# Routing of the tokens taken out of a stage of its own, in a four-layer kernel on one core

## What was changed

The third stage and its barrier are removed. The gate weight, its split, the constants of the recurrence, the comparison mask and the selection matrix are made in the first stage. The first six pieces of expert weights are loaded at the start of the attention stage (six slots instead of five). Logits are now made with the tokens as the stationary operand, 128 tokens by 8 experts at a time, six small matmuls for a tile, so that nothing has to be turned before the softmax. Eight tiles (token groups 0 and 3) are routed in 13 parts behind the attention's last chunks; the other eight (groups 1 and 2) get their logits at the start of the fourth stage and are routed in 13 parts beside its steps. The fourth stage converts the blocks 0, 1 and 2 of expert weights at its start, and each later block three steps' worth ahead instead of four.

```diff
-SLOTS = 5
-AHEAD = 4
+SLOTS = 6
+AHEAD = 3
...
+        def logits_of(pe, bank, us):
+
+            for k_, u in enumerate(us):
+                sl = slice(tiles_in_order[u] * P, (tiles_in_order[u] + 1) * P)
+                n = 0
+                for k in range(KD):
+                    for a, w in ((lT_hi, gw_[0]), (lT_hi, gw_[1]), (lT_lo, gw_[0])):
+                        mm = pe.matmul(bank[:, (u % N8) * NE:(u % N8 + 1) * NE], a[:, k, sl], w[:, k, :], start=(n == 0), stop=(n == 5))
+                        n += 1
+            return mm
...
+        def route(dve, ch, bank, half, part):
+
+            a, b = cmp_
+            pairs_ = S[:].rearrange("p t (g e) -> p t g e", e=2)
+            logits = bank[:, 0:N8 * NE].rearrange("p (t e) -> p t e", e=NE)
...
+            if part == 0:
+                if half is not None:
+                    dve.wait_ge(sem("logits"), half + 1)
+                step(dve.tensor_reduce(lone[:, 0], logits, AX.X, ALU.max))
+                dve.tensor_tensor(S[:], logits, over(lone[:, 0]), ALU.subtract).then_inc(sem("l_less"), 1)
+            elif part == 1:
+                dve.wait_ge(sem("l_exped"), 1)
+                step(dve.tensor_reduce(lone[:, 0], S[:], AX.X, ALU.add))
+                step(dve.reciprocal(lone[:, 1], lone[:, 0]))
+                step(dve.tensor_tensor(S[:], S[:], over(lone[:, 1]), ALU.mult))
+                ch.inc(dve.tensor_reduce(G[:, 0], pairs_, AX.X, ALU.max))
+            elif part in (2, 6, 7):
+                src, n = (G[:, 0], 4) if part == 2 else (M[:], NE)
+                other, mine = sides(src, n)
+                ch.wait()
+                if part != 7:
+                    ch.inc(dve.tensor_tensor(a[:, :, 0:n, 0:n], other, mine, ALU.is_gt))
+                if part != 6:
+                    ch.inc(dve.tensor_tensor(b[:, :, 0:n, 0:n], other, mine, ALU.is_equal))
+            elif part in (3, 8):
+                n = 4 if part == 3 else NE
+                ch.wait()
+                ch.inc(dve.tensor_tensor(b[:, :, 0:n, 0:n], b[:, :, 0:n, 0:n], tri[:, 0:n, 0:n].unsqueeze(1).to_broadcast([P, N8, n, n]), ALU.mult))
+            elif part in (4, 9):
+                n = 4 if part == 4 else NE
+                ch.wait()
+                ch.inc(dve.tensor_tensor(a[:, :, 0:n, 0:n], a[:, :, 0:n, 0:n], b[:, :, 0:n, 0:n], ALU.add))
+            elif part in (5, 10):
+                n, dst = (4, G[:, 1]) if part == 5 else (NE, R[:])
+                ch.wait()
+                step(dve.tensor_reduce(dst, a[:, :, 0:n, 0:n], AX.X, ALU.add))
+                step(dve.tensor_scalar(dst, dst, 1.5, None, ALU.is_lt))
+                if part == 5:
+                    ch.inc(dve.tensor_tensor(M[:].rearrange("p t (g e) -> p t g e", e=2), pairs_,
+                                             G[:, 1].unsqueeze(3).to_broadcast([P, N8, 4, 2]), ALU.mult))
+            elif part == 11:
+                ch.wait()
+                step(dve.tensor_tensor(M[:], M[:], R[:], ALU.mult))
+                step(dve.tensor_copy(w3[:, :, 0:NE], M[:]))
+                ch.inc(dve.tensor_tensor(M[:], M[:], w3[:, :, 0:NE], ALU.subtract))
+            else:
+                ch.wait()
+                step(dve.tensor_copy(w3[:, :, NE:2 * NE], M[:]))
+                step(dve.tensor_tensor(M[:], M[:], w3[:, :, NE:2 * NE], ALU.subtract))
+                dve.tensor_copy(w3[:, :, 2 * NE:3 * NE], M[:]).then_inc(sem("l_split"), 1)
+
+        def less_exp(act, half):
+            act.wait_ge(sem("l_less"), half + 1)
+            act.activation(S[:], S[:], ACT.Exp).then_inc(sem("l_exped"), 1)
+
+        def turn_routes(pe, bank, half):
...
+                    if s in (1, 2, 3, 4, 5, 6):
+                        plan.append(("constants", s - 1))
...
+                        sp.dma_start(gwr[:], gw).then_inc(sem("gw_in"), 16)
+                        sp.dma_start(lb[:], l_b).then_inc(sem("gates_in"), 16)
+                        sp.dma_start(lam[:], l_lam).then_inc(sem("gates_in"), 16)
...
+                        sp.dma_start(self32, sel).then_inc(sem("sel_in"), 16)
...
+                left = [("logits", u) for u in range(N8)]
                 while state["behind"] < n_chunks:
                     one_behind()
+                    plan += left[:2]
+                    left = left[2:]
                 for k in range(LAG):
                     values_planned(n_chunks - LAG + k)
-                while later or sums_due:
+                    plan += left[:2]
+                    left = left[2:]
+                assert not left
+                parts = [("route", part) for part in range(N_PARTS)]
+                while later or sums_due or parts:
                     if sums_due and ("o_turn", (sums_due[0], 1)) in plan:
                         sum_heads()
                     pass_steps()
+                    if parts:
+                        plan.append(parts.pop(0))
...
+                        def logits(u):
+                            if u == 0:
+                                pe.wait_ge(sem("exped"), n_chunks - 3)
+                                pe.wait_ge(sem("t_hi"), t_index["x_turn", N8 - 1] + 1)
+                                pe.wait_ge(sem("t_lo"), t_index["x_turn", N8 - 1] + 1)
+                            m = logits_of(pe, pS[n_chunks % 4], [u])
+                            if u == N8 - 1:
+                                m.then_inc(sem("logits"), 1)
...
+                        for n, piece in enumerate(expert_sources[:SLOTS]):
+                            sp.dma_start(slot_of(raw, (piece,), n), piece).then_inc(sem("first_in"), 16)
+                        sp.wait_ge(sem("first_in"), 16 * SLOTS)
...
-                @block.scalar
-                def _(act):
-                    act.wait_ge(sem("gw_in"), 16)
-                    act.activation(gw_[0][:], gwr[:], ACT.Copy).then_inc(sem("gw_hi"), 1)
-                    act.wait_ge(sem("lambda_out"), 1)
-                    act.activation(z[:, 0, :], z[:, 1, :], ACT.Exp, scale=-1.0).then_inc(sem("exp_lambda"), 1)
-                    for n in range(3 * AHEAD):
-                        piece_hi(act, raw, expert_pieces, n)
-                        if n % 3 != 2 or n // 3 >= NB:
-                            continue
-                        tb = n // 3
-                        act.wait_ge(sem("logits"), tb + 1)
-                        act.activation(lgT[:, tb * BT:(tb + 1) * BT], pg[tb % 2][0:NE, :], ACT.Copy).then_inc(sem("logits_out"), 1)
-                    act.wait_ge(sem("logits_less"), 1)
-                    act.activation(S[:], S[:], ACT.Exp).then_inc(sem("router_exp"), 1)
-                    for b in range(2):
-                        act.wait_ge(sem("routes_turned"), b + 1)
-                        act.activation(wT[:, b * 1024:(b + 1) * 1024], pw[b][0:3 * NE, :], ACT.Copy).then_inc(sem("routes_out"), 1)
...
-                    pe.wait_ge(sem("gw_lo"), 1)
-                    for tb in range(NB):
-                        if tb >= 2:
-                            pe.wait_ge(sem("logits_out"), tb - 1)
-                        q = 0
-                        for k in range(KD):
-                            for i, j in ((0, 0), (0, 1), (1, 0)):
-                                mm = pe.matmul(pg[tb % 2][:], gw_[i][:, k, :], xT[j][:, k, tb * BT:(tb + 1) * BT], start=(q == 0), stop=(q == 5))
-                                q += 1
-                        mm.then_inc(sem("logits"), 1)
-                    pe.wait_ge(sem("logits_out"), NB)
-                    for t in range(NT):
-                        mm = pe.transpose(pr_[:, t * NE:(t + 1) * NE], lgT[:, t * P:(t + 1) * P], ident[0:NE, 0:NE])
-                    mm.then_inc(sem("logits_turned"), 1)
-                    pe.wait_ge(sem("routes_split"), 1)
-                    for b in range(2):
-                        for t in range(8):
-                            mm = pe.transpose(pw[b][0:3 * NE, t * P:(t + 1) * P], w3[:, 8 * b + t, :], identb[:])
-                        mm.then_inc(sem("routes_turned"), 1)
...
-                    ranks(R[:], M[:], NE)
-                    step(dve.tensor_scalar(R[:], R[:], 1.5, None, ALU.is_lt))
-                    step(dve.tensor_tensor(M[:], M[:], R[:], ALU.mult))
...
+            for part in range(N_PARTS):
+                at_slot(1 + 3 * part // 2, "route", part)
+            at_slot(3 + 3 * (N_PARTS - 1) // 2, "route_turn", 1)
             for m in range(NFQ):
                 at_slot(2 * (NMOE - NFM + m) + 2, "pieces", ("q", m))
-            plan = [("up", 0), ("up", 1), ("gate", 0), ("split", 0), ("gate", 1)] + [step for slot in slots for step in slot]
+            plan = [("pieces", 0), ("logits", 1), ("route_turn", 0), ("up", 0), ("pieces", 1), ("up", 1), ("gate", 0), ("split", 0), ("gate", 1),
+                    ("pieces", 2)] + [step for slot in slots for step in slot]
...
+                        if kind == "moe" and tb == 0:
                             pe.wait_ge(sem("w_lo"), piece_no[m] + 3)
```

(161 more changed lines are left out.)

124 lines of the change are left out of this document (14 added, 110 removed).

## The program it belongs to

```python
x = x + _layernorm(attention(_layernorm(x)))            # 16 heads
h = _layernorm(x)
logits = h @ gate_weight.T                              # 2048 x 8
scores = softmax(logits)
group_scores = scores.reshape(T, 4, 2).max(-1)          # keep 2 groups of 4, then 2 experts
masked = where(expert is in a kept group, scores, 0)
wmat = masked, with all but its 2 largest of 8 set to 0
e = (silu(h @ gate_w[n].T) * (h @ up_w[n].T)) @ down_w[n].T      # 8 experts n, 176 wide
shared = silu(h @ sh_gate_w.T) * (h @ sh_up_w.T) @ sh_down_w.T   # 352 wide
x = x + _layernorm(sum_n wmat[:, n] * e[n] + shared)
x = x + _layernorm(gated linear recurrence(_layernorm(x)))
x = x + _layernorm(quantized gated feed-forward(_layernorm(x)))
```

## The kernel as it stood

| | us |
|---|---|
| time, median of 3 runs (lowest, highest) | 1697.91 (1697.68, 1703.39) |
| the profiled execution's own time | 1701.13 |
| its span in the profile | 1699.4 |
| TensorE matmul busy | 1560.8 (92%) |
| VectorE busy | 1182.0 (70%) |
| ScalarE busy | 1020.6 (60%) |
| GpSimd busy | 306.5 (18%) |

### Its profile

How to read it: one execution, slowest core, us unless ns; L and a number is a source line. 1 busy time by engine, 2 the same in 40 slices (tenths; PEclk the granted TensorE clock), 3 DMA queues, 4 the chain that set the end, 5 groups by cost and what they waited for, 6 DMA issues and landing times. The chain is left out here.

```text
span 1699.4 us, 38029 instructions
## 1 busy us (share of the span) xinstructions
PE 1560.8 (92%) x14452; PEld 1309.5 (77%) x14452; DVE 1182.0 (70%) x2472; ACT 1020.6 (60%) x2009; POOL 306.5 (18%) x752
## 2 busy tenths in 40 slices
PE   6789998999999999999999999999839999989997
PEld 4577787877788788888888888888727877867886
DVE  4567777776777777787787788778655546576564
ACT  3456665765666666677677667667524455545573
POOL 5411111111111211211211121221000002020231
PEclk9889999999999999999999999999969999999999
DMA  7000000000000000000000000000013100000000
GB/s 221 0 1 1 2 2 1 2 2 2 1 2 2 1 2 2 1 2 2 2 2 2 2 2 2 2 2 2 2 41 84 40 1 1 1 29 13 1 26 25
DMA packets 27524, 22.47 MB, mean 13 GB/s; under 512 B 9660, under 2 KB 25148, under 8 KB 27220
## 3 DMA queue, kind: packets, MB, share of 16 engines
q1 hardware_dynamic: 27348, 20.05, 4.1%
HBM read 17.95 MB, written 2.10 MB: 12 GB/s over the span
## 5 line engine op out<-in xcount | busy, mean ns | idle before, releaser
L784 ACT ACTIVATE pT_hi<-pT 128x512 f16<-128x512 f32 (+3 forms) x640 | 341.5, 534 | 302.7 <-PE pT L702 300.1
L905 DVE TENSOR_TENSOR pT_lo<-pT,pT_hi 128x512 f16<-128x512 f32 (+3 forms) x640 | 387.6, 607 | 147.5 <-ACT pT_hi L784 141.3
L773 ACT ACTIVATE pr<-pS,nmx 128x512 f32<-128x512 f32 (+3 forms) x640 | 401.1, 627 | 21.6 <-DVE nmx L896 19.8
L893 DVE TENSOR_REDUCE cmx<-pS 128x1 f32<-128x512 f32 x576 | 339.0, 617 | 65.4 <-PE pS L689 60.9
L702 PE MATMUL pT<-ident,pr 128*128 128x128 f32 x2176 | 348.3, 276 | 16.0 <-DVE pT_lo L905 14.5
L702 PEld LDWEIGHTS pT<-ident,pr 128*128 128x128 f32 x2176 | 253.1, 140 | 54.9 <-ACT pr L773 23.8
L687 PE MATMUL pS<-lT_hi,qT_hi 128*128 128x512 f32 (+2 forms) x640 | 281.5, 440 | 4.2 <-ACT pr L773 2.7
L744 PE MATMUL pO<-c_hi,pT_hi 128*128 128x65 f16 x2176 | 265.7, 194 | 18.4 <-DVE O L923 17.8
L745 PE MATMUL pO<-c_lo,pT_hi 128*128 128x65 f16 x2176 | 266.5, 193 | 0.0
L746 PE MATMUL pO<-c_hi,pT_lo 128*128 128x65 f16 x2176 | 263.7, 192 | 0.0
L1308 PE MATMUL pGU<-lT_hi,W_all 128*128 128x512 f32 (+1 forms) x640 | 221.1, 405 | 16.1 <-ACT sgb L1388 12.1
(11 more groups left out here) (268 smaller groups left out, 2461.5 us busy)
## 6 DMA issues: line engine op xcount, KB each, us to landing
X<-in_x SPq DMA_DIRECT2D x4, 512.0 KB, 6.2
wo<-in_w_o SPq DMA_DIRECT2D x1, 2048.0 KB, 11.1
out<-X SPq DMA_DIRECT2D x8, 256.0 KB, 2.0
raw<-in_wd SPq DMA_DIRECT2D x14, 128.0 KB, 2.2
raw<-in_wg SPq DMA_DIRECT2D x13, 128.0 KB, 2.7
raw<-in_wu SPq DMA_DIRECT2D x13, 128.0 KB, 2.6
wqn<-in_w_qn SPq DMA_DIRECT2D x1, 1536.0 KB, 16.3
raw<-in_qg SPq DMA_DIRECT2D x6, 128.0 KB, 2.5
```

The source lines that it names most:

```text
L773: act.activation(pr[:, at % RING, 0:n * P], pS[at % 4][:, 0:n * P], ACT.Exp, bias=nmx[:, p % 4:p % 4 + 1]).then_inc(sem("exped"), 1)
L784: act.activation(pT_hi[:, a % 4, 0:chunk[a][2] * P], src, ACT.Copy).then_inc(sem("t_hi"), 1)
L893: ch.inc(dve.tensor_reduce(cmx[:, p % 2, c:c + 1], pS[at % 4][:, 0:n * P], AX.X, ALU.max))
L905: dve.tensor_tensor(pT_lo[:, a % 4, 0:w], src, pT_hi[:, a % 4, 0:w], ALU.subtract).then_inc(sem("t_lo"), 1)
```

## Measured

About level: a run takes 0.36% less time than it did.

The changed kernel took 1693.52 us (median of 15 runs, 1688.21 to 1697.14), the kernel before beside it 1700.41 us (15 runs, 1697.35 to 1703.41). The ratio is 0.9964, with a 95% interval of 0.9954 to 0.9973: 0.36% faster, 6 to 7 us where 15.7 were foreseen.

The account below looks back on a forecast made before the run. TensorE was taken to set the pace in the expert steps, but not between attention and experts. Terms: -35.7 + 11 + 5 + 2 + 2 = -15.7 us, so 1682 us, range 1674 to 1690.

Parts of the forecast that it names:

- Taking out the router stage: Between attention and experts: the whole stretch to the first expert matmul lies on the path, with one barrier; -35.7 us.
- The attention's end: First half's 48 logits matmuls, about 5 us at full clock, mostly in gaps; VectorE chain delays last layer norms; together +5 us.
- The start of the fourth stage: Second half's 48 logits matmuls at half clock, some 9 us, plus 2 us for routes' turning and copying; +11 us.
- The expert steps: Beside the steps: second routing chain, 8 us, fits VectorE's free time; 2 us lost to the order.
- the strongest way to a slower kernel: Expert steps: VectorE falls behind, holding up TensorE's hidden tiles; with early-load delay, 1708 us; slower by over 0.5%: chance 0.03.
- The first stage: Some 20 tiny VectorE operations and three early loads land where GpSimd and VectorE are well filled; +2 us.

## Review

### Why the prediction was wrong

**The main cause of the outcome.** Taking out the router stage gave back what was foreseen: from the start of the stage behind the attention to the first expert matmul it took 35.7 us before and 12.5 after. But the new logits are 96 matmuls with 128x128 weights and only 8 moving columns each, and they took TensorE's clock down. In the attention's end it had stood at 1.00 of full speed from 1220 to 1230 us; in the changed kernel it was 0.50 there, from 1217.4 to 1231.4 us, while TensorE was busy for 10.00 of 10 us, and so the second half of these logits, the last transposes and most of the last output projections ran at half speed. With the same matmuls made 256 columns wide in the attention's end alone, the clock stayed at 1.00 and the kernel took 1687.74 us in place of 1693.52; with those at the start of the expert steps wide too, 1683.65. Against the forecast 8.8 us were missing (6.9 us faster by the medians, 15.7 foreseen). The narrow matmuls' effect on the clock took 9.9 by the medians, some 8 by the ratios to the kernel before; but only the 5.8 of the attention's end (some 5 by the ratios) had been priced at nothing, as half clock at the start of the expert steps was in the forecast for the logits there. The rest of the 8.8 is made up of the other terms below. The Trainium skill, "TensorE: Matmul & The Clock Gate", section "Why this matters for your kernels", asks for no long idle gaps between bursts of matmuls against a fall of the clock. Taken alone that would have kept the clock here, and the measurement decides: from 1210.7 us to the fall at 1217.4 the trace shows one gap, of 0.83 us, which ends at 1212.17; the kernel with 256 columns has the same gap, of 0.84 us, and keeps its clock, and with 42 of the 48 matmuls left out TensorE idled for more than half of the same 10 us at clock 1.00.

**The attention's end, foreseen as 5 us more: 14.4 measured.** This is the step that failed. I took about 0.10 us for a small matmul with its weight load, and full clock, and thought that most of it would fall into gaps. At full clock it was 0.11; but half of them ran at 0.21, 7.8 us in all, and the clock, priced at nothing, was lost for their neighbours. Three experiments take the 14.4 us apart. The clock is 6.2 us (256 columns). Leaving out 42 of the 48 saved 9.7 us, so 3.5 are the matmuls' own time at full clock, out of 4.7 for 42 at 0.11: less fell into gaps than foreseen. The routing parts on VectorE are 4.4 us: leaving them out shortened the stretch by that. That makes 14.1. The parts can be added, as the first two lie ahead of the last turning of the attention's output (O), where 9.8 us were lost, and the third behind it, where 4.6 were. For the routing parts I had reasoned from VectorE's busy time, 3.34 of 10 us; but its operations at the end form chains with GpSimd and ScalarE, the parts in between them delay the last layer norm by 1.1 us, and the last parts run on for 3.3 us behind it, when nothing else is left to do.

**The start of the fourth stage, foreseen as 11 us: 12.5 measured.** 9 us for 48 logits matmuls at half clock and 2 for the routes' turning: 10.3 and 2.2. The size was nearly right, the view of it too narrow: half clock was taken as given. With 256 columns the clock rose during the logits, and stage start to first expert matmul took 9.2 us. For the weight load, the Trainium skill, "TensorE: Matmul & The Clock Gate", section "LDWEIGHTS (loading the stationary operand)", gives the columns divided by 1.2 in ns, by which I estimate 107 ns for 128. The trace agrees at full clock, with 0.11 us a matmul for 8 columns; at half clock it was 0.21, and there the measurement decides.

**The expert steps, foreseen as 2 us more for the routing in VectorE's order: 4.8 measured.** The reason was wrong as well. It was not the routing: with the second and the third block of expert weights converted ahead of the logits the same stretch was 0.7 us above the kernel before, with all routing still in it. 4.1 us came from the third step, which waited 2.34 us for its block because its conversion had been put behind the second step's gate, and from the clock, which was at 0.66 behind that wait (from 1275 to 1280 us); without the wait it was 1.00 there. The exact size is less sure than the cause: with only the routing parts of the attention's end left out, the same stretch was 3.4 us shorter too, with this wait still in it. What I had held to be the strongest way to a slower kernel, that VectorE falls behind in the steps and TensorE waits for it, did not come: from 1310 to 1320 us VectorE was busy 8.58 of 10 us in place of 6.57, and TensorE all 10.00. I read in the diff that a block less was made ahead, and priced none of it.

**The first stage, foreseen as 2 us more.** The first scores matmul of the attention came 1.1 us later (83.28 for 82.23 us), but between 81.93 and 83.28 in the seven traces of kernels with the change, so these traces show no sure cost. The attention then was ahead, by 1.6 us at its first turning of O (162.74 for 164.30 us) and by 2.4 us near its end. The windows from 60 to 100 us, before and after:

```profile
60.00:100.00 40.00, 27.69 (x136) 22.00 (x137) 16.24 (x29) 11.51 (x22) 9.42 (x24) 0.76 0.00 0
```
```profile
60.00:100.00 40.00, 26.59 (x154) 21.07 (x153) 18.03 (x33) 13.63 (x27) 11.53 (x28) 0.83 0.08 20
```

At 95 us the clock fell in the trace before and didn't in the one after: it stood at 0.50 and at 1.00 from 95 to 100 us. All seven traces of kernels with the change have 0.83 there, but of the kernel before there is one, and what keeps the clock up was not tested: this stays open.

### What to carry to other kernels

Price a small matmul with a weight load of its own by that load, and then ask what it does to the clock of everything beside it: a busy share of 10 out of 10 did not keep the clock here, and more moving columns at the same cost did. A chain that is moved beside a drain is hidden only as far as the drain lasts and has no chains of its own on that engine; its tail, and each operation put between two dependent ones, is on the path. Where work ahead of a loop is cut by a block, follow that block to the step that needs it.

### What the runs showed of the hardware

TensorE's granted clock fell from 1.00 to 0.50 in the middle of dense work: matmuls of 128x8 with a 128x128 weight load each took 2.7 of the 3.5 us in front of the fall. It stayed at 0.50 through the other half of them and through 5.9 us of other matmuls behind them, most of them output projections with 256 columns. It did not fall with 128x256 in their place. At full clock 128x8 and 128x256 with their weight loads followed each other equally fast, at 0.11 us, so the added columns were free: repeating the operand by a stride of zero, with no copy in memory, in all 96 logits matmuls made the kernel 9.9 us faster by the medians. At the start of the expert steps 48 matmuls of 128x8 in a row, 10.3 us of them, left the clock at 0.50; with 256 columns it rose before they were over.
